# Layer 1 of the last chunk by seven block products, with other load slots, steps and addresses

**Trace summary.** How to read it: one execution, slowest core, us unless ns; L and a number is a source line. 1 busy time by engine, 2 the same in 40 slices (tenths; PEclk the granted TensorE clock), 3 DMA queues, 4 the chain that set the end, 5 groups by cost and what they waited for, 6 DMA issues and landing times.

```text
span 482.1 us, 6633 instructions
## 1 busy us (share of the span) xinstructions
PE 468.5 (97%) x2455; PEld 391.2 (81%) x2455; DVE 284.8 (59%) x504; ACT 242.3 (50%) x580; POOL 0.7 (0%) x6
## 2 busy tenths in 40 slices
PE   8999998989999999999999999999999999999996
PEld 8989986867787788888888878888888878888883
DVE  4599778684937877675625877766624642110125
ACT  4895676756583366665653266665553321110112
POOL 0000000000000000000000000000000000000000
PEclk9999999998999999999999999999999999999999
DMA  7989545663446231843255141553234000433200
GB/s 273 363 306 392 170 156 193 223 228 133 163 144 265 75 110 39 293 157 141 90 196 212 40 145 37 216 230 126 87 96 167 1 0 1 175 111 151 87 0 2
DMA packets 18850, 72.28 MB, mean 150 GB/s; under 512 B 2305, under 2 KB 4353, under 8 KB 14721
## 3 DMA queue, kind: packets, MB, share of 16 engines
q1 hardware_dynamic: 18818, 71.86, 42.2%
HBM read 63.45 MB, written 8.40 MB: 149 GB/s over the span
## 4 chain that ended last, share of the span: by engine, by line
PE 79%; DVE 11%; DMA 4%; issue 2%; ACT 2%; SPq 0%; DVEq 0%; ACTq 0%
PE work L789 17%; PE work L791 16%; PE work L790 16%; PE gps L814 8%; PE acc L789 7%; PE acc L791 7%; PE acc L790 7%; DMA xraw<-x_t 4%; DVE xs L548 1%; DVE turned L606 1%; DVE turned L595 1%; DVE xs L546 1%; ACT grams L416 1%; DVE w1s L661 1%; PE gps L827 1%
## 5 line engine op out<-in xcount | busy, mean ns | idle before, releaser
L416 ACT ACTIVATE grams<-gps 32x216 f32<-32x216 f32 (+1 forms) x384 | 131.5, 342 | 90.8 <-PE gps L814 87.2
L789 PE MATMUL work<-h1h,w1s 128*128 128x512 f32 x256 | 102.5, 400 | 0.0
L791 PE MATMUL work<-h1l,w1s 128*128 128x512 f32 x256 | 101.3, 396 | 0.0
L790 PE MATMUL work<-h1h,w1s 128*128 128x512 f32 x256 | 100.5, 393 | 0.0
L448 ACT ACTIVATE act_out<-work,bias 128x512 f32<-128x512 f32 (+1 forms) x64 | 42.4, 663 | 91.4 <-PE work L791 90.1
L814 PEld LDWEIGHTS gps<-xs 128*123 128x123 f32 x384 | 54.9, 185 | 15.6 <-issue 7.0
L814 PE MATMUL gps<-xs 128*123 128x224 f32 x384 | 57.3, 272 | 5.1 <-DVE featL L628 4.3
L637 DVE CAST h2h<-act_out 128x512 fp32r<-128x512 f32 x40 | 17.0, 426 | 75.4 <-ACT act_out L448 75.4
L564 DVE SCALAR_TENSOR_TENSOR grams<-grams 123x216 f32<-123x216 f32 x48 | 18.4, 382 | 68.3 <-ACT grams L416 68.3
L791 PEld LDWEIGHTS work<-h1l,w1s 128*128 128x128 f32 x256 | 48.4, 189 | 11.2
L789 PE MATMUL work<-featH,w0l 126*128 126x512 f32 (+5 forms) x160 | 56.4, 353 | 0.8 <-ACT act_out L455 0.8
(11 more groups left out here) (72 smaller groups left out, 514.1 us busy)
## 6 DMA issues: line engine op xcount, KB each, us to landing
xraw<-x_t SPq DMA_DIRECT2D x64, 432.0 KB, 4.8
w1s<-w_parts SPq DMA_DIRECT2D x24, 1024.0 KB, 4.8
w_parts<-w1s SPq DMA_DIRECT2D x8, 1024.0 KB, 4.8
stage<-w_t SPq DMA_DIRECT2D x8, 512.0 KB, 5.7
w0raw<-w_t SPq DMA_DIRECT2D x4, 512.0 KB, 7.3
w2raw<-w_t SPq DMA_DIRECT2D x4, 512.0 KB, 8.2
x0raw<-x_t SPq DMA_DIRECT2D x4, 256.0 KB, 6.3
w3raw<-w_t SPq DMA_DIRECT2D x1, 512.0 KB, 9.7
```

The lines of the kernel that those rows point to most:

```text
L416: last = act.activation(grams2[rows, h // 2 % 2, at:at + HALF_GROUPS, :, :], src[:, :, :, q * EVEN:q * EVEN + INPUTS], ACT.Copy)
L789: pe.matmul(dst, wl, ah, start=start, stop=False)
L790: pe.matmul(dst, wh, ah, start=False, stop=False)
L791: return pe.matmul(dst, wh, al, start=False, stop=stop)
```

**Timings so far.**

| what | value |
|---|---|
| median of 3 runs | 483.64 us |
| time of the profiled execution | 484.02 us |
| its span, mean granted clock | 482.1 us, 0.996 |
| TensorE matmul busy | 468.5 us (97%), 2455 records |
| VectorE busy | 284.8 us (59%) |
| ScalarE busy | 242.3 us (50%) |
| moved by DMA | 72.28 MB |

**Reference program.**

```python
def _L0_rec_ref(bottom_output, W0, b0, ..., W4, b4):      # bottom_output: [2048, 27, 128] float32
    BATCH, NUM_INPUTS, EMB = (4096, 27, 128)
    TOP_SIZES = [1024, 1024, 512, 256, 1]
    _TRIL_R, _TRIL_C = np.tril_indices(NUM_INPUTS, k=-1)
    b = bottom_output.shape[0]
    bottom_mlp_output = bottom_output[:, 0, :]
    interaction = jnp.einsum('bnd,bmd->bnm', bottom_output, bottom_output)
    interaction_flat = interaction[:, _TRIL_R, _TRIL_C]
    zero_pad = jnp.zeros((b, 1), bottom_output.dtype)
    x = jnp.concatenate([bottom_mlp_output, interaction_flat, zero_pad], axis=1)
    x = jax.nn.relu(x @ W0.T + b0)
    x = jax.nn.relu(x @ W1.T + b1)
    x = jax.nn.relu(x @ W2.T + b2)
    x = jax.nn.relu(x @ W3.T + b3)
    return x @ W4.T + b4
```

**Change tried.** Layer 1 of the last chunk is computed in 4 sets. A set pairs output tile i with tile 4 + i, and halves the inner dimension (4 blocks of 128 each) and the samples (256 columns each), so that it is a 2 x 2 block product; seven block products P1 to P7 of 4 x 3 matmuls with 256 columns, and sums, take the place of eight. Sums of weights (`s_sum`) are made by VectorE from reloaded raw weights, differences of activations (`t_sum`) from the ReLU outputs of layer 0, whose tiles come in pairs in the last chunk, and the products are put together by `set_sum`. ScalarE writes the rounded part of layer 0 and layer 1 directly by a second ReLU there. Apart from this, the raw x slots in chunk 0 become 12 (8 of them in the place of h1h and after), the order of VectorE's and ScalarE's work at the start, the steps of the grams and of the weight parts in chunk 0 are others, the first half gram of chunk 1 comes ahead, featH and what follows start at a multiple of 128 bytes, and each chunk's answers are stored by a DMA of their own.

```diff
+FIRST_SLOTS = 2 * XSLOTS
...
+SETS = MT1 // 2
+HALF = CHUNK // 2
+KQ = KT1 // 2
+WQ = KQ * P
+L0_ORDER = [t for i in range(SETS) for t in (i, SETS + i)]
+L1_ORDER = [t for i in range(SETS) for t in (SETS + i, i)]
+BLOCKS = ("P1", "P5", "P6", "P2", "P7", "P4", "P3")
+SUMS = ("U2", "U4", "C11", "U3", "C22", "C21", "C12")
...
+        y = sb("y", [1, CHUNK])
+        used = -(-nc.sbuf_base // 32) * 32
+        sb("lead", [P, -used % ALIGN // 4])
+        featH, featL = sb("featH", [P, KT0, CHUNK], f32r), sb("featL", [P, KT0, CHUNK], f32r)
+        with nc.sbuf_tensor("xfirst", [P, FIRST_SLOTS, SCOLS], f32) as xfirst:
+            pass
+        h1h, h1l = sb("h1h", [P, MT0, CHUNK], f32r), sb("h1l", [P, MT0, CHUNK], f32r)
+        h2h, h2l = sb("h2h", [P, 2, CHUNK], f32r), sb("h2l", [P, 2, CHUNK], f32r)
...
+        P1_OUT, U2, U3, U4 = (w0raw[:, 0, n * HALF:(n + 1) * HALF] for n in range(4))
+        a22 = h1l[:, 0:KQ, HALF:].rearrange("p k (t c) -> p k t c", t=2)
...
+        def place(name):
+            bank = {"P1": gps[:, 0, :], "P7": gps[:, 0, :], "P5": work[:, 0, :], "P6": gps[:, 1, :], "P4": gps[:, 1, :],
+                    "P2": work[:, 1, :], "P3": work[:, 1, :]}[name]
+            return bank[:, 0:HALF]
...
-        plans = [plan([2, 6, 10, 14, 19], 2, STEPS - 3)] + [plan([1], 3, STEPS - 6)] * (CHUNKS - 2) + [({}, {})]
+        plans = [plan(1, [2, 7, 12, 17, 22], 11, 2, STEPS - 4)] + [plan(0, [1], 10, 3, STEPS - 6)] * (CHUNKS - 2) + [({}, {})]
...
-        W0_AFTER = [6, 8, 10, 12]
-        W0_HI_AFTER = [6, 8, 10, 12]
+        W0_AFTER = [9, 11, 12, 14]
+        W0_HI_AFTER = [8, 10, 12, 14]
         W4_AT = 12
         WARM = 15
-        TRANSPOSE_AT = SLICES_SUB + 3
+        TRANSPOSE_AT = SLICES_SUB + 2
...
-        W1_AT = {38: 2, 50: 3, 62: 4, 74: 5, 86: 6, 98: 7}
-        W2_AT = {34: 0, 54: 1, 78: 2, 102: 3}
-        W3_AT = 106
+        W1_AT = {36: 2, 47: 3, 62: 4, 72: 5, 86: 6, 98: 7}
+        W2_AT = {33: 0, 58: 1, 77: 2, 103: 3}
+        DENSE_AT, W3_AT = 112, 114
+        S_SUM_AT = {115: 0, 116: 1, 117: 2, 118: 3}
...
+                if n < XSLOTS + FIRST_SLOTS:
+                    sp.dma_start(first_slot(p), x_t[n, :, :]).then_inc(x_first[p], 16)
+                    return
+                if n < SLICES:
+                    sp.wait_ge(xpad_done, n - XSLOTS - FIRST_SLOTS + 1)
+                elif n < SLICES + XSLOTS:
+                    sp.wait_ge(xpad_done, n - XSLOTS + 1)
...
+            def load_raw(i):
+                if i:
+                    sp.wait_ge(s_sums, 4 * i)
+                else:
+                    sp.wait_ge(w1_done, MT1)
+                for n, m in enumerate((i, SETS + i)):
+                    sp.dma_start(stage[:, n, :], w1[m, :, :]).then_inc(raw_in[n], 16)
+            def load_a22(i):
+                if i:
+                    sp.wait_ge(block_done, nth_block(i - 1, "P4"))
+                else:
+                    sp.wait_ge(tile_done, tiles(LAST - 1, 1, MT1 - 1))
+                for t in range(2):
+                    sp.dma_start(a22[:, :, t, :].bitcast(f32),
+                                 w1_parts[SETS + i, :, t, WQ:].rearrange("p (k c) -> p k c", k=KQ)).then_inc(a22_in, 16)
+            def refill_set(i):
+                sp.wait_ge(block_done, nth_block(i - 2, "P2"))
+                sp.dma_start(w1s[:, i % 2, :, :].bitcast(f32), w1_parts[i, :, :, :]).then_inc(w1_in[i % 2], 16)
...
+                if c == LAST and layer == 0:
+                    ge(act, t_sums, 4 * (m // 2))
                 cols = columns(c) if layer == 0 else slice(0, CHUNK)
                 act.activation(act_out[:, slot(layer, m, more), cols], bank[:, cols], ACT.Relu,
                                bias=bias[:, row:row + 1]).then_inc(relu_done, 1)
+                if c == LAST and layer == 0:
+                    kept_cols = split_columns(c, layer, m)
+                    act.activation(h1h[:, row, kept_cols], bank[:, kept_cols], ACT.Relu, bias=bias[:, row:row + 1])\
+                       .then_inc(direct_hi, 1)
...
+            def p1_out(i):
+                act.wait_ge(block_done, nth_block(i, "P1"))
+                if i:
+                    act.wait_ge(sum_done, nth_sum(i - 1, "C11"))
+                act.activation(P1_OUT, place("P1"), ACT.Copy).then_inc(copy_done, 1)
+            def relu_set(pos):
+                row = MT0 + L1_ORDER[pos]
+                act.wait_ge(sum_done, nth_sum(pos // 2, "C12" if pos % 2 else "C21"))
+                if pos == MT1 - 1:
+                    act.wait_ge(block_done, len(BLOCKS) * SETS + 1)
+                full = act_out[:, slot(1, pos), :]
+                act.activation(h2h[:, pos % 2, :], full, ACT.Relu, bias=bias[:, row:row + 1]).then_inc(direct_hi, 1)
+                act.wait_ge(direct_hi, MT0 + pos + 1)
+                act.activation(full, full, ACT.Relu, bias=bias[:, row:row + 1]).then_inc(relu_done, 1)
...
+            def s_sum(i, n):
+                if n == 0:
+                    if i == 0:
+                        dve.wait_ge(gram_done, HALVES * CHUNKS)
+                    if i >= 2:
+                        dve.wait_ge(block_done, nth_block(i - 2, "P3"))
+                    for r in range(2):
+                        dve.wait_ge(raw_in[r], 16 * (i + 1))
+                ge(dve, s_sums, 4 * i + n)
+                a11, a12, a21, a22 = stage[:, 0, 0:WQ], stage[:, 0, WQ:], stage[:, 1, 0:WQ], stage[:, 1, WQ:]
+                s1, s2, s3, s4 = (sf[:, i % 2, j, :] for j in range(4))
+                dst, one, other, op = ((s1, a21, a22, ALU.add), (s2, s1, a11, ALU.subtract),
+                                       (s3, a11, a21, ALU.subtract), (s4, a12, s2, ALU.subtract))[n]
+                dve.tensor_tensor(dst, one, other, op).then_inc(s_sums, 1)
+            def s_lo_part(i, n):
+                dve.wait_ge(s_sums, 4 * i + 4)
+                dve.wait_ge(s_hi, 2 * i + n + 1)
+                two = slice(2 * n, 2 * n + 2)
+                dve.tensor_tensor(sl[:, i % 2, two, :], sf[:, i % 2, two, :], sh[:, i % 2, two, :].bitcast(f32),
+                                  ALU.subtract).then_inc(s_lo, 1)
+            def t_sum(k, n):
+                right, left = slice(HALF, CHUNK), slice(0, HALF)
+                b1, b2 = act_out[:, 0, :], act_out[:, 1, :]
+                t2, t3, t4 = (tf[:, k, j, :] for j in range(1, 4))
+                b12 = b1[:, right] if k else t3
+                dst, one, other = ((t2, b1[:, right], b1[:, left]), (t2, b2[:, right], t2),
+                                   (t4, b2[:, left], t2), (t3, b2[:, right], b12))[n]
+                ge(dve, t_sums, 4 * k + n)
+                dve.tensor_tensor(dst, one, other, ALU.subtract).then_inc(t_sums, 1)
...
+            def last_even(k):
+                if k == 0:
+                    dve.wait_ge(pairs_t, SUBS * CHUNKS)
+                dve.wait_ge(relu_done, nth(LAST, 0, 2 * k) + 1)
+                t_sum(k, 0)
+                if k == 0:
+                    dve.tensor_copy(tf[:, 0, 2, :], act_out[:, 0, HALF:]).then_inc(b12_kept, 1)
+                split(LAST, 0, 2 * k, h1h[:, k, :], h1l[:, k, :])
+                t1_lo_part(k)
+                if k:
+                    dve.wait_ge(t_hi, 2 * k)
+                    t_lo_part(k - 1, slice(1, 4))
+            def last_odd(k):
+                tile = KQ + k
+                dve.wait_ge(t_lo, (1, 2, 4, 6)[k])
+                dve.wait_ge(relu_done, nth(LAST, 0, 2 * k + 1) + 1)
+                if k == 0:
+                    dve.wait_ge(b12_kept, 1)
+                if k < KQ - 1:
+                    for n in range(1, 4):
+                        t_sum(k, n)
+                    split(LAST, 0, 2 * k + 1, h1h[:, tile, :], h1l[:, tile, :])
+                else:
+                    t_sum(k, 1)
+                    t_sum(k, 2)
+                    dve.wait_ge(t_sums, 4 * k + 3)
+                    late_parts(k, 1, 1)
+                    split(LAST, 0, 2 * k + 1, h1h[:, tile, :], h1l[:, tile, :])
+                    t_sum(k, 3)
+                    dve.wait_ge(t_sums, 4 * k + 4)
+                    late_parts(k, 2, 2)
+                    late_parts(k, 3, 3)
...
+            def set_sum(i, name):
+                first, second = act_out[:, 1, :], act_out[:, 0, :]
+                left, right = slice(0, HALF), slice(HALF, CHUNK)
+                dst, block, part = {"U2": (U2, "P6", P1_OUT), "U4": (U4, "P5", U2), "C11": (first[:, left], "P2", P1_OUT),
+                                    "U3": (U3, "P7", U2), "C22": (second[:, right], "P5", U3),
+                                    "C21": (second[:, left], "P4", U3), "C12": (first[:, right], "P3", U4)}[name]
+                dve.wait_ge(block_done, nth_block(i, block))
+                if name == "U2":
+                    dve.wait_ge(copy_done, i + 1)
+                else:
+                    dve.wait_ge(sum_done, nth_sum(i, name) - 1)
+                dve.tensor_tensor(dst, place(block), part, ALU.add).then_inc(sum_done, 1)
...
```

(158 more changed lines are left out.)

209 lines of the change are left out of this document (158 added, 51 removed).

**Effect.** The edit saved 1.6% of the run time.

The changed kernel takes 476.35 us (median of 4 runs, 474.74 to 477.51), the kernel before 483.69 us in the same comparison. The ratio is 0.9841 with a 95% interval of 0.9819 to 0.9863, so 1.6% faster.

The account below looks back on a forecast made before the run. The prediction took the last chunk as bound by TensorE and summed 483.6 - 5.6 (blocks) + 0.5 (slower stretches) + 0.7 (new waits) - 1.7 (start) = 477.5 us, with a range of 471.5 to 481 us.

Parts of the forecast that it names:

- Blocks, a gain of 5.6 us: Layer 1, last chunk: 336 products of 256 columns at 38.6 us replace 192 of 512 at 44.2 us, gaining 5.6 us.
- 0.5 for slower stretches: Taken off the 5.6 us gain, since the rows of chunk 0 also show slightly slower stretches.
- 0.7 for waits: New TensorE waits allowed in the first set, after the last layer 0 tile, and at the change of chunk: 0.7 us.
- The price of a 256-column product: Read in chunk 0 over twelve steps from 51.77 to 53.15: 0.115 us each, weight loads included.
- The price of a 512-column product: Read in layer 1 of the last chunk over four steps, 425.95 to 426.87: one starts every 0.230 us.
- The sums fit beside TensorE: Last chunk: a set's sums on VectorE and ScalarE take some 9 to 10 us, against about 15 us of TensorE work.
- The strongest way to lose: Second ReLU reads, differences and extra weight loads stall 6 tiles and 4 sets about 1 us each: 10 us, ending at 487 us.
- The start, 1.7 us: Start and chunk 0: twelve slots and new steps together counted as 1.7 us saved, as VectorE is loaded there too.
- the 4.3 us of waits for featL: Time that gram products wait for featL, which the new steps aim at: 4.3 us.
- twelve slots that let x run ahead: At the start, where DMA is full, x runs ahead of the layer 0 weights; part of the 1.7 us.
- Addresses, counted as nothing: Alignment of the buffers shows in no row; given nothing, with a small chance of much.

**Why the prediction held in its total and missed in its terms.**

The forecast was 477.5 us with a range of 471.5 to 481; 476.35 us was measured. Main cause: the new steps of chunk 0, that is the points at which grams, features and weight parts are woven into it, not the seven blocks. With only those steps put back the kernel took 482.5 us, 6.2 us more, and its layers 1 and 2 of chunk 0 went from 80.88 to 86.65 us. The seven blocks brought 2 us. That the total came out so near is luck: two terms were off by over 2 us, in opposite directions.

**Blocks, a gain of 5.6 us less 0.5 for slower stretches and 0.7 for waits: the mechanism was right and the size was off by more than half.** With layer 1 of the last chunk as 8 tiles of 512 columns again and all else as changed, layers 1 and 2 there took 65.37 us, and 63.30 us with the blocks: 2.07 us. With the old start put back and the blocks kept, the kernel took 481.5 us, 2.0 us less than before. Three things made up the difference. The price of a 256-column product was read at 12 steps where it ran at 0.115 us; in the blocks it is 0.120 us, and 336 of them cost 40.3 us, not 38.6. The trace of the kernel before has that pace too, earlier in the same part (27 steps, 0.119 us each):

```profile
36.77 0.28 PE L790 MATMUL work<-featH,w0h 128*128 128x256 f32 x1
...
39.98 0.28 PE L790 MATMUL work<-featH,w0h 126*128 126x256 f32 x1
```

The price of a 512-column product was read over four steps as 0.230 us; over the 288 products of layers 1 and 2 at the new addresses it is 65.37 / 288 = 0.227 us, so what was removed cost 43.6 us and not 44.2. The rest, 43.6 - 40.3 - 2.1 = 1.2 us, is in two places: the first set took 11.07 us and the others 10.06 (its waits and the refilling of TensorE behind them), and layer 2 between the blocks ran slightly slower, 22.05 against 21.85 us. The width halved but the cost of a product did not: 0.120 is 53% of 0.227. One eighth of the array's work was saved, 5.5 us of 43.6, and 2.07 us, 38% of it, arrived.

**The sums fit beside TensorE: right.** The forecast gave VectorE and ScalarE 9 to 10 us of sums in a set, beside 15 us of TensorE's. In layers 1 and 2 of the last chunk VectorE was busy 35.4 of 63.3 us, 8.8 us a set. The waits of TensorE for the sums, all in the first set, are 0.5 us, near the 0.7 us allowed; with the refilling, that set is 1.0 us longer than the others. The strongest way to lose, stalls of 1 us at each tile and set from ScalarE's second read, the differences and the extra loads, did not come.

**The start, 1.7 us: mis-sized, with one event missed.** Up to the first product of chunk 1 the changed kernel is 4.4 us ahead (148.86 against 153.26 us), and with the new start alone the whole kernel took 478.0 us, 5.5 us less than before with the new addresses in it. The forecast had seen the 4.3 us of waits for featL and took less than half of them, for VectorE's load. They went whole, with 1.0 us for h2l: TensorE's idle time in layers 1 and 2 of chunk 0 fell from 5.60 to 0.35 us. VectorE's work there did not become less (60.82 and 61.75 us), only its order against TensorE's steps changed, so its load was no ground for a discount. The other half of the term, twelve slots that let x run ahead, shows no gain: with the steps alone put back, slots, order, early half gram and addresses together left chunk 1 starting 2.1 us later than before. As large as that is a new wait of 2.1 us that the forecast did not have: the last memsets of the pads were put behind a split of 1.66 us, and TensorE may not go on without them. With only those memsets moved ahead the kernel took 474.2 us, 2.2 us less than the changed kernel.

**Clock: not in the sum.** Before the change and after it, a wait of over 2 us can be followed by 3.4 us at 1.2 GHz, a mean granted clock of 0.72 over 6 us in one place (6 x 0.28 = 1.7 us lost by the clock, 1.5 us by the start times) and 0.80 in the other. It came in some executions and not in others: of seven profiles with such a wait three have it. It is in those of both kernels compared here, so it cancels in their total and misleads in the stretches: 1.5 of the 7.3 us by which chunk 0's layers 1 and 2 became shorter in the profile are this stretch, gone from there, and as much is in the halves of layer 0 that became longer.

**Addresses, counted as nothing: small here, but not nothing.** With layer 1 of the last chunk back in 8 tiles, and so the same products as before, the last chunk's layers 1 and 2 took 0.64 us less at the new addresses and chunks 1 and 2 some 0.3 us less each; the halves of layer 0 took 0.5 us more, as the kernel with the old start and the new addresses shows. That the multiple of 128 bytes does it is refuted: with nothing but a pad of 64 bytes that brings the data of the kernel before to such multiples, the time rose to 487.4 us against 484.2 us.

**The tail, not in the sum: 0.7 us lost.** From layer 3 to the end went from 12.18 to 12.86 us. Up to the issue of the last store it is the same (10.40 and 10.43 us after layer 3's first product); the end comes 1.8 us after the issue before and 2.4 us after it now. The two issues in the timelines, kernel before and kernel after:

```profile
480.37 0.31 SPq L391 DMA_DIRECT2D out<-stage  x1
```

```profile
472.84 0.51 SPq L445 DMA_DIRECT2D out<-y  x1
```

The DMA view from 466 us on, kernel before and kernel after:

```profile
DMA packets 3, 0.02 MB, mean 1 GB/s; under 512 B 1, under 2 KB 1, under 8 KB 1
```

```profile
DMA packets 144, 0.00 MB, mean 0 GB/s; under 512 B 144, under 2 KB 144, under 8 KB 144
```

One row of 8 KB with all answers became the 2 KB of the last chunk in runs of 16 bytes. That the small runs cost the 0.7 us is read from this alone; it was not tried by itself.

By the spans, the 6.9 us are then 4.4 for the start, 2.1 for the blocks and 1.1 for addresses after chunk 0, less 0.7 for the tail. The forecast had 1.7, 4.4 net, nothing and nothing: it gave the blocks 2.3 us too much and the start 2.7 us too little, and these errors nearly cancelled.

**What to carry to other kernels.**

Price a product at the width, buffers and neighbours that it will have, over many of its steps: when a saving is one eighth, an error of 4% in the pace of what replaces it eats a third of it. Where an engine is full, list every wait of it by name: if the releaser has idle time (here VectorE was busy 60.8 of 88.2 us around the waits), a change of order can take it away whole, and each new order has to be read for what now stands ahead of the last thing that the full engine needs. Test a bundle part by part; here the part with the elaborate algebra brought 2.0 us and the moved step numbers brought 5.8.

**What the runs showed of the hardware.**

A product of 512 columns of fp32r started every 0.227 to 0.234 us, and one of 256 columns every 0.113 to 0.120 us, at a granted clock of 1.00. A part of this follows where the buffers lie. A shift of 64 bytes of the features and activations moved the two widths in opposite directions: 12 products of 256 columns went from 1.42 to 1.37 us with their data moved and from 1.44 to 1.36 us with their weights moved, and chunk 1, of 512 columns, from 110.49 to 111.66 us. Another part does not: with layer 1 in 8 tiles in every chunk, its products started every 0.2305 us in chunks 1 and 2, with grams woven in, and every 0.2267 us in the last chunk, from the same buffers. The Trainium skill, TensorE: Matmul & The Clock Gate, section Wait — 56ns, not 53.3ns?, gives 215.7 ns for back-to-back products of 512 columns. No layout here came to it: 227 ns was the best, and for this kernel the measurement decides. Neither what in the layout sets the pace nor what slows the woven chunks was tried; a kernel that moves its buffers should be timed for that alone.

A wait of TensorE of 2.1 us was followed by 3.4 us at half clock in three of seven profiles, and not in the others, some of them in the same place of nearly the same kernel; with the wait cut to 0.5 us the four executions lay within 0.3 us of each other.
